# One core, transformer MLP phase: another order of stages, and another rule that places the steps of a threshold search in them

## The diff under test

```diff
--- before.py
+++ after.py
@@ -1462,9 +1462,9 @@
                     act.wait_ge(u_ok, NBITS * k + i)
                 else:
                     act.wait_ge(t0_ok, k + 1)
-                    wait(act, hm_ok, TPC * k)
+                    wait(act, hm_ok, TPC * k - 1)
                 wait(act, p_ok, NBITS * k + i)
-                nc.scalar.activation(kept[1][:, :], ax[k % 2][:, 1, :], ACT.Sign, scale=-1.0, bias=TF[:, 1:2],
+                nc.scalar.activation(kept[0][:, :], ax[k % 2][:, 1, :], ACT.Sign, scale=-1.0, bias=TF[:, 1:2],
                                      accum_out=cnt[:, 1:2]).then_inc(c1_ok, 1)
 
             def silu(s, j):
@@ -1506,10 +1506,9 @@
                     bits = [(k, item) for k, item in slot.items if item < NBITS]
                     if s.kind in ("f1", "f2"):
                         silu(s, n)
-                        for k, i in bits[:1]:
-                            signs(k, i)
+                        if bits and bits[0][1]:
+                            signs(*bits.pop(0))
                         high(s, n)
-                        bits = bits[1:]
                     elif s.kind == "gates":
                         gate_parts(s, n)
                     else:
@@ -1704,16 +1703,22 @@
 
     def source(self, name, c):
         return self.sources.get((name, c))
+FFN_ALONE = (3, 6)
 
 
 def mlp_order(NC):
 
-    order = [("f1", 0), ("gates", 0), ("f1", 1), ("f1", 2), ("gates", 1), ("down", 0)]
-    for k in range(1, NC - 3):
-        order += [("f1", k + 2), ("f2", k - 1), ("gates", k + 1), ("down", k)]
-    order += [("f1", NC - 1), ("gates", NC - 2), ("down", NC - 3)]
-    order += [("f2", NC - 4), ("gates", NC - 1), ("down", NC - 2)]
-    return order + [("f2", NC - 3), ("f2", NC - 2), ("down", NC - 1), ("f2", NC - 1)]
+    ffns = [("f1", 1), ("f1", 2)]
+    for k in range(NC - 3):
+        ffns += [("f1", k + 3), ("f2", k)]
+    ffns += [("f2", NC - 3), ("f2", NC - 2)]
+    order = [("f1", 0), ("gates", 0)]
+    for k in range(NC):
+        first, second = ffns[0], ffns[1] if k not in FFN_ALONE else None
+        ffns = ffns[1 if second is None else 2:]
+        order += [first, ("gates", k + 1), second] if k else [first, second, ("gates", k + 1)]
+        order.append(("down", k))
+    return [s for s in order if s and s != ("gates", NC)] + [("f2", NC - 1)]
 
 
 def mlp_stages(NC, GU, DU):
@@ -1788,22 +1793,28 @@
     evictions = {"f1": 430, "f2": 430, "gates": 530, "down": 460}
     costs = [2450] * N_BITS + [80, 1740, 150, 950, 3180, 1650, 1900, 250, 250, 1740, 150, 150, 1740, 150, 950, 3180,
                                1650, 1900]
-    for k in range(NC):
-        first = at["gates", k] + 1
-        own = [(slot, spans[s.kind], evictions[s.kind] + 700 * len(slot.taken) + 1800 * len(slot.stats)
-                + 1100 * len(slot.scaled) + 1400 * len(slot.lows))
-               for s in stages[first:at["down", k]] for slot in s.slots][:-2]
-        length = sum(span for _slot, span, _duty in own)
-        work = sum(duty for _slot, _span, duty in own) + sum(costs)
-        item = passed = done = 0
-        for slot, span, duty in own:
-            passed += span
-            done += duty
-            while item < len(costs) and (done + costs[item] // 2) * length <= passed * work:
-                slot.items.append((k, item))
-                done += costs[item]
-                item += 1
-        own[-1][0].items += [(k, n) for n in range(item, len(costs))]
+    first, last = at["gates", 0] + 1, at["down", NC - 1]
+    own = [(p, slot, spans[s.kind], evictions[s.kind] + 700 * len(slot.taken) + 1800 * len(slot.stats)
+            + 1100 * len(slot.scaled) + 1400 * len(slot.lows))
+           for p, s in enumerate(stages[first:last], first) for slot in s.slots]
+    items = [(k, n) for k in range(NC) for n in range(len(costs))]
+    budget = 0
+    for n, (p, slot, span, duty) in enumerate(own):
+        rate = 0
+        for k in range(NC):
+            ahead = [(l, d) for q, _slot, l, d in own[n:] if q < at["down", k]][:-2]
+            left = sum(costs[item] for c, item in items if c <= k)
+            if left and ahead:
+                rate = max(rate, (left + sum(d for _l, d in ahead)) / sum(l for l, _d in ahead))
+        budget = min(budget + span * rate - duty, 6000)
+        while items and p > at["gates", items[0][0]]:
+            k, item = items[0]
+            left = sum(q < at["down", k] for q, _slot, _l, _d in own[n:])
+            if budget < costs[item] // 2 and left > 3:
+                break
+            slot.items.append(items.pop(0))
+            budget -= costs[item]
+    assert not items
     return stages
```

## The program it belongs to

```python
x = x + attention(layernorm(x))            # x: (2, 1024, 512), 2048 tokens
x = x + ffn(layernorm(x))                  # "f1": 512 -> 1792 -> 512
x = x + topk_mlp(layernorm(x))             # "gates" and "down": 512 -> 1376 -> 512
x = x + ffn(layernorm(x))                  # "f2": the weights of f1 again

def ffn(x):                                # weights dequantized from 4-bit integers
    return (silu(x @ gate) * (x @ up)) @ down

def topk_mlp(x):
    s = silu(x @ w_gate.T)                 # 1376 per token
    _, idx = top_k(-abs(s), 688)           # the 688 smallest magnitudes of each token
    s[idx] = 0
    return (s * (x @ w_up.T)) @ w_down.T
```

## Where the time went without the edit

| | |
|---|---|
| profiled execution: time / span | 2174.31 us / 2172.5 us |
| PE busy | 2016.4 us (93%) |
| DVE busy | 1556.7 us (72%) |
| ACT busy | 1019.6 us (47%) |
| POOL busy | 551.5 us (25%) |
| granted clock, mean | 0.97 |
| search count on DVE, L1536, x248 | 406.4 us, 1639 ns each |
| search count on ACT, L1467, x248 | 357.0 us, 1440 ns each |

### Its profile

One profiled execution on the slowest core, in us unless ns is written; L12 is line 12 of the kernel. 1 busy time (PEld: TensorE's weight loads), 2 busy tenths in 40 slices (PEclk: granted clock), 3 DMA queues, 4 the chain that ended last, 5 costly groups with the idle time before them and its releaser, 6 DMA issues.

```text
span 2172.5 us, 38409 instructions
## 1 busy us (share of the span) xinstructions
PE 2016.4 (93%) x14288; PEld 1234.3 (57%) x14288; DVE 1556.7 (72%) x2736; ACT 1019.6 (47%) x1658; POOL 551.5 (25%) x587
## 2 busy tenths in 40 slices
PE   5887999999999987899999999999999988889989
PEld 2342344444444345677677677677677665656756
DVE  6665677777777332279878778778788799898951
ACT  3221365565565621156356355355364464645611
POOL 2223454743532332111211111111112111111221
PEclk9897799999999988999999999999999999999999
DMA  7666235432333063020310310410400402122000
GB/s 260 230 211 178 73 94 134 126 93 68 93 84 95 21 217 146 27 79 1 105 53 2 124 53 1 138 40 1 161 17 1 166 2 105 53 97 70 11 10 11
DMA packets 115657, 187.35 MB, mean 86 GB/s; under 512 B 43201, under 2 KB 68177, under 8 KB 115521
## 3 DMA queue, kind: packets, MB, share of 16 engines
q1 hardware_dynamic: 91344, 133.22, 19.7%
q0 software_dynamic: 9088, 32.12, 5.1%
q10 hardware_dynamic: 15088, 20.19, 2.6%
HBM read 151.59 MB, written 33.62 MB: 85 GB/s over the span
## 4 chain that ended last, share of the span: by engine, by line
PE 45%; DVE 13%; issue 3%; ACT 1%; POOL 1%; DVEq 0%; ACTq 0%; POOLq 0%
PE ga L1364 10%; PE ub L1364 10%; PE acc L1374 10%; DVE junk L1536 5%; PE acc L1416 5%; PE ga L1392 4%; PE ub L1392 4%; DVE pat L1540 2%; DVE h L1593 1%; PE d_tr L1213 1%; DVE kept L1581 1%; PE d_tr L1403 1%; DVE T L1542 0%; DVE junk L1571 0%; POOL pp L1331 0%
## 5 line engine op out<-in xcount | busy, mean ns | idle before, releaser
L842 DVE TENSOR_REDUCE mx<-s 128x1 f32<-128x512 f32 (+3 forms) x608 | 380.6, 660 | 126.8 <-PE s L731 73.2
L1467 ACT ACTIVATE kept<-ax,T 128x1376 f16<-128x1376 f32 x248 | 357.0, 1440 | 123.7 <-DVE T L1542 115.4
L823 ACT ACTIVATE pr<-s 128x1024 f32<-128x1024 f32 (+3 forms) x352 | 300.9, 868 | 241.4 <-PE s L750 179.3
L1536 DVE TENSOR_SCALAR_CACHE_REDUCE junk<-ax,T 128x1376 f16<-128x1376 f32 x248 | 406.4, 1639 | 3.2
L1326 POOL TENSOR_TENSOR lohi<-h,lohi 128x256 f16<-128x256 f32 x224 | 165.2, 738 | 874.6 <-ACT lohi L1478 874.5
L1364 PE MATMUL ga<-xT_f,w_gate 128*128 128x256 f16 x2688 | 332.9, 274 | 19.8 <-DVE h L1593 16.8
L1364 PE MATMUL ub<-xT_f,w_up 128*128 128x256 f16 x2688 | 331.8, 274 | 0.0
L1374 PE MATMUL acc<-w_down,lohi 128*128 128x512 f16 x1344 | 326.2, 379 | 1.5 <-POOL lohi L1326 1.5
L1364 PEld LDWEIGHTS ga<-xT_f,w_gate 128*128 128x128 f16 x2688 | 262.4, 98 | 96.6 <-DVE h L1593 25.3
L1364 PEld LDWEIGHTS ub<-xT_f,w_up 128*128 128x128 f16 x2688 | 263.9, 98 | 31.4
L728 PE MATMUL s<-K,Q 65*128 65x512 f16 (+3 forms) x768 | 245.0, 344 | 26.1 <-DMA K<-onerow 13.0
(11 more groups left out here) (142 smaller groups left out, 2416.2 us busy)
## 6 DMA issues: line engine op xcount, KB each, us to landing
ring<-wgu_scr SPq DMA_DIRECT2D x64, 688.0 KB, 5.3
ring<-wd_scr SPq DMA_DIRECT2D x24, 768.0 KB, 4.7
wgu_scr<-tk_h POOLq DMA_DIRECT2D x16, 344.0 KB, 6.4
q_scr<-qk_h ACTq DMA_DIRECT2D x16, 256.0 KB, 4.0
k_scr<-qk_h ACTq DMA_DIRECT2D x16, 256.0 KB, 2.5
v_scr<-v_f ACTq DMA_DIRECT2D x16, 256.0 KB, 2.7
Q<-q_scr SPq DMA_DIRECT2D x32, 128.0 KB
K<-k_scr SPq DMA_DIRECT2D x32, 128.0 KB
```

What stands on the lines that cost most here:

```text
L823: nc.scalar.activation(pr[:, kb % 2, j0:j1, 0:w], scores, ACT.Exp, scale=SCALE).then_inc(e2_ok, 1)
L842: nc.vector.tensor_reduce(dst, s1[u % 2][:, 0:(j1 - j0) * w].rearrange("p (j k) -> p j k", k=w), AX.X, ALU.max).then_inc(r1_ok, 1)
L1467: nc.scalar.activation(kept[1][:, :], ax[k % 2][:, 1, :], ACT.Sign, scale=-1.0, bias=TF[:, 1:2], accum_out=cnt[:, 1:2]).then_inc(c1_ok, 1)
L1536: nc.vector.tensor_scalar(junk[:, :], ax[k % 2][:, 0, :], TF[:, 0:1], -float(KZERO), ALU.is_lt, ALU.add, accum_out=cnt[:, 0:1]).then_inc(c ...
```

## On the chip

Change in run time: -0.39%.

The changed kernel takes 2168.9 us (median of 22 runs, 2163.84 to 2180.57); the kernel before, timed beside it, takes 2178.18 us (22 runs, 2168.67 to 2190.99). The ratio is 0.9961, with a 95% interval of 0.9943 to 0.998: faster, by about 9 us. Forecast were 2148 us, 25 us less than before, and a range from 2141 to 2158. The profiled execution took 2164.9 us, with a span of 2163.1.

The account below looks back on a forecast made before the run. TensorE was taken to bound the MLP phase nearly everywhere, the search the two short periods. From 2173.3 us, 28.4 saved idle time and 3 given back make 2147.9, taken as 2148 us, range 2141 to 2158.

Parts of the forecast that it names:

- The two one-FFN periods are bound by the search, not by TensorE: MLP periods 5 and 6: VectorE's search sets the end; setting them apart saves 14.3 and 14.1 us, together 28.4.
- VectorE would be 90% busy over a full and a short period, or less: MLP phase: a full and a short period need 237 us of VectorE, 264.6 of TensorE, so TensorE sets the end.
- 3 us as given back: Periods 1, 2, 4 and 5, FFN directly ahead of down: TensorE loses 0.75 us more at each entry, 3 us.
- The mechanism named: FFN ahead of down: its last GpSimd low part queues behind the masking product, down's first copy waits; 0.75 us each.
- The 0.75 us: Extra TensorE loss per entry of down behind an FFN: 0.89 and then 1.83 us, against 1.97 behind gates.
- The floor of a short period: Short periods: about 104.3 us of TensorE busy time plus the usual 1.62 idle is what remains of each.
- The way to the other side that the prediction named: Items bunched in FFN slots delay the gated product, 5 us in each of eight periods: 2188 us; chance of slower 0.03.
- Crowded slots: Some slots crowded with items: a reason to end above 2148 us, up to 2158, with no term in the sum.

## Looking back

### Why the prediction was right in its direction and wrong in its size

**The two one-FFN periods are bound by the search, not by TensorE: right.** They lasted 120.2 and 119.8 us; in the new kernel they last 106.3 and 107.4. That is 26.2 us, where 28.4 was forecast. It takes both halves of the change: with the new order and the old placement the short periods still took 118.5 and 119.0 us (whole kernel 2181.4 us against 2180.2 for the kernel before, ratio 0.9993), and with the old order and the new placement 119.5 and 119.4 us (2204.6 us, ratio 1.0082). Only when gates k+1 stand between the two FFNs, and the stream may use them, can a part of the next search run ahead of its period.

**VectorE would be 90% busy over a full and a short period, or less, so TensorE should again set the end: right for the sum, misleading for the slots.** VectorE did keep up on average: it was busy for 505 of the 593 us of periods 0 to 3, 85%. A share over a period does not say whether its work stands where TensorE has something else to do.

**The prediction counted 3 us as given back, 0.75 us at each of the four entries of down that now stand behind an FFN: this is the step that failed.** It was 17.0 us, at all of the five full periods (158.7 us before, one 159.6; 162.0 to 162.5 after), and a further part of it hid in the short ones. The mechanism named, a masking product on GpSimd ahead of the last low part, was not the one. The new placement pays out search steps at the worst slots.

Behind gates, whose last two slots take no items in periods 0, 3 and 6, the saved budget put three steps into the first two slots of down. TensorE waited 2.5 us each time for the low part that VectorE makes of a transposed block. With at most one item in every second down slot these three periods became 3.3, 3.3 and 4.4 us shorter (1.1 us of the last is a lower granted clock in that one stage).

In the other four periods the loss is in the FFN ahead of down, 62.0 to 62.3 us where it takes 58.3 with the old placement. Its last two slots now hold steps of the next chunk. TensorE waits there for the low part that GpSimd makes of the gated product, 2.4 us in two periods and 1.35 in two others. Its first slots, behind gates, are crowded too: TensorE waits 0.5 to 1.8 us for the gated product itself. The remaining 0.6 to 0.7 us of each is recorded as busy time.

With at most one item in every second down slot, and none in the last two slots ahead of down, the kernel took 2141.7 us against 2180.2, ratio 0.9813 (0.9783 to 0.9842). The five full periods together were then only 1.2 us longer than in the kernel before, not 17.0, and the short ones took 103.0 us. So the main cause of the measured outcome is this: the freed short periods brought 26 us, and search steps that crowd the first slots of down and the FFN ahead of it took 17 of them back. The faster variant moves no stage and drops no work. It also moves the items in the FFN's first slots, so what the last two slots cost was not measured by itself.

**The entry behind an FFN is by itself no dearer than behind gates.** With the new order and the old placement, which leaves the last two slots ahead of down empty, two of the four periods took 158.56 us, where a full period took 158.70 with gates ahead of down. The other two took 159.8, and their 1.3 us more are inside the down stage, which held more steps. TensorE waited for no low part of GpSimd's ahead of any of the four. The 0.75 us had been read from the entry of the last down, where VectorE had been busy for 38.8 of 40 us shortly before and the masking product came late.

**The floor of a short period was set too high.** The prediction took 104.3 us of TensorE busy time plus 1.6 idle as what is left. With the crowded slots kept clear the same kind of period, with the same instructions on TensorE, lasts 103.0 us with 101.4 busy. So 2.9 us of the busy time of the stalling period were not work, and some 5.7 us of possible gain in the two periods were not seen.

**The way to the other side that the prediction named** was that items bunched in FFN slots make the gated product late, 5 us in each of eight periods. It acted in part: TensorE's waits for the gated product in the first slots of four FFNs are 4.9 us of the loss. The rest stands at the seams between stages, and the five full periods lost 2.8 to 3.8 us each. The prediction used it for the chance of a slower kernel alone. Crowded slots it named besides as a reason to end above 2148 us, with 10 us of room, and counted nothing for them in the sum. The slot lists that the new rule makes could have been written out by hand from the diff, and would have shown two items in slot 0 of down 0.

**How ScalarE's order makes the wait.** In the changed kernel the gated product was ready at 1241.42 us, but the copy of its high part began at 1242.56, right behind the 1.44 us sign. The Trainium skill's "PSUM — Partial Sum Buffer", section "Engine vs sequencer instructions", states that the queues of ScalarE, VectorE and GpSimd are strict FIFO; the trace agrees, with 1.14 us between the two. Moving the sign behind the copy in these slots, and nothing else, cut the two waits from 2.43 to 1.33 us and from 1.35 to 0.47 in the other two periods; the kernel took 2169.5 us against 2180.4, ratio 0.9936. The other part is a late gated product: it began 3.1 us behind TensorE's products for it in the changed kernel, 3.0 us with the sign moved, and 0.46 us with no step in these slots. VectorE has its search step ahead of it, and with the sign moved ScalarE's other input for it comes late as well. How this part divides between the two engines was not tried.

### What to carry to other kernels

Work that fills idle time on a helper engine is free only in slots where the bound engine has something else to go on with. Here that was not so in the first slots of down (3.3 us for three steps) and in the last two of the FFN ahead of it (1.35 to 2.4 us). A placement rule needs slots at such seams that it leaves clear, and it must not pay out its saved budget right behind them. When a placement rule changes, write out its slots and look at the first and last ones of each stage before trusting average shares. And to size what a stalled stage can give back, take the length of the same stage where it runs unstalled, not its busy time.

### What the runs showed of the hardware that had not been expected

A subtraction on VectorE over one column, a finishing item of the search (L1558, L1557 in the changed kernel), took 0.19 us in the short periods of the kernel before, and 2.72 in full ones, while a masking product ran on GpSimd. In the changed kernel, around 1346 us:

```profile
1346.63 2.79 POOL L1331 TENSOR_TENSOR pp<-pp,kept 128x1376 f32<-128x1376 f32 x1 [14.04 <-DVE kept L1585]
1346.78 2.65 DVE L1557 TENSOR_TENSOR step<-succ,T 128x1 f32<-128x1 f32 x1
```

It ends 0.01 us behind the masking product. The Trainium skill's "SBUF — State Buffer", section "SBUF: two separate sides", states that a VectorE operation with two inputs in SBUF and a GpSimd operation that reads SBUF exclude each other for the whole instruction; the trace agrees, with 2.65 us for one column. In the kernel before, all masking products of periods 0 to 6 ran in gates slots; in the changed one, six of the fourteen run in FFN slots. TensorE's wait of 1.16 us for `h` at 1353.95 stands behind the one shown, which ends in the FFN's first slot. What share of the waits for `h` comes from it was not tried.

TensorE's granted clock fell for a moment in some of the crowded down stages. Down 3 and down 6 of the changed kernel hold the same items:

```profile
1512.44:1531.43 18.99, 16.25 (x82) 7.79 (x80) 15.70 (x34) 11.40 (x21) 0.00 (x0) 1.00 0.35 117
1943.66:1963.74 20.08, 17.55 (x81) 8.56 (x79) 15.89 (x34) 11.52 (x21) 0.00 (x0) 0.92 0.32 102
```

The second had a mean granted clock of 0.92, so part of it ran at 1.2 and not at 2.4 GHz, and it took 1.09 us more. Ahead of the fall TensorE had idled 1.62 and 2.54 us around one block of products, but it had done so in down 3 as well. Of the thirteen down stages with three steps in their first two slots, in three kernels, ten had a mean of 0.91 or 0.92 and three of 1.00. A stage that was not crowded fell too: with at most one item in every second down slot, down 2 had a mean of 0.87 and took 18.0 us, not 15.7, behind waits of 2.65 and 1.31 us. Down 5 of the same run had the same waits ahead of it and took 15.7. Why the one stage fell and the other did not stays open.
